# A new hand-made order for the first thirteen steps of a fused recurrent-attention and gated-FFN kernel

## The edit

`schedule` is gone. What each engine does up to and with step 12 (`FIRST = 13`) is written out call by call, in another order; from step 13 on a loop does what the generator did. For this, several helpers are cut in parts that can be placed apart (`vo`, `u` and `base` by half, `softplus` in Exp and Ln, `w_exp` in two times four heads, `gate` and `silu` by half, `decays` in two, `gate_softmax` and `gate_expand`). The amount of work is the same.

```diff
 GpSimd's queue and work
-    memset sg; x2 x3 x4 x5; wq0 wq1; idf, idh, rbx; wk0 wk1; ones_h, ab2; x6 x7 x8 x9; wal0 wal1;
-    memsets; x10 x11; wait s_qsb 1; wv0 wv1; wait s_qsb 6; wo0 wo1; ... wb0 wb1 in step 9
+    x2 x3 wq0 x4 wq1 x5; sg; wk0 wk1 x7 wal0 x6; idf, idh, rbx, ones_h, ab2, memsets; x9 wal1 x8;
+    wait s_qsb 6; wo0; x10; wait s_qsb 1; wv0 wv1 wo1; x11; mask(0) wst_round(0)
+    state_weights(0) mask(1) wb0 mask(2) mask(3) wb1 ...

 TensorE, head
-            xT(0)
-            xT(1)
-            xT(2)
-
-            xT(3)
-            for i in range(3):
-                q(i, 0)
-            xT(4)
-            for i in range(3):
-                q(i, 1)
-            xT(5)
-            q(3)
-            q(4)
-            q(5)
-            for i in range(HEAD):
-                k(i)
-                if i in (3, 5):
-                    xT(HEAD + i // 2 - 1)
...
-            for i, kb, c in schedule(NS + L):
...
+            xT(0)
+            q(0, 0)
+            xT(1)
+            rm(0)
+            xT(2)
+            q(1, 0)
+            q(0, 1)
+            q(1, 1)
+            xT(3)
+            q(2, 0)
+            q(2, 1)
+            xT(4)
+            q(3)
+            q(4)
+            k(0)
...
+            alpha(0)
+            rm(1)
+            xT(6)
+            alpha(1)
...
+            alpha(8)
+            k(8)
+            q(9)
+            back(1)
+            k(9)
+            vo(0, 0)
+            vo(0, 1)
...
+            alpha(9)
+            vo(5, 1)
+            xT(10)
...
+            q(10)
+            u(0, 0)
+            k(10)
+            back(3)
+            alpha(10)
+            base(0, 0)
...
 TensorE, steps 13 and on: the state product goes ahead of the mix
+            for i in range(FIRST, NS + L):
...
+                base(j, 0)
+                base(j, 1)
                 if i >= NS:
-                    chains(c)
-                if j >= 0:
-                    mix(j)
-                    if j % 2 == 1 and j // 2 < NP - 1:
-                        state(j // 2)
+                    chains(i)
+                if j % 2 == 1 and j // 2 < NP - 1:
+                    state(j // 2)
+                mix(j)

 state, because it no longer stands behind the mix
             def state(p):
 
+                e.wait_ge(s_ulo, 2 * p + 2)
+                e.wait_ge(s_uhi, 2 * p + 2)
                 e.wait_ge(s_eer, 2 * p + 2)

 VectorE, last ten steps (the drain): the gates' softmax goes behind w_sum and u_out
                 if i >= NS and i % 2 == 0 and (i - 4) // 2 < NP:
                     gate_max((i - 4) // 2)
-                    gate_softmax((i - 4) // 2)
...
                 w_sum(...)
                 u_out(j)
+                if i >= NS and i % 2 == 0 and (i - 4) // 2 < NP:
+                    gate_softmax((i - 4) // 2)
+                    gate_expand((i - 4) // 2)
```

More of the change, by code:

```diff
@@ L238, in build_nc, with load_w @@
         NCONST = 13
[L243 to L259, removed]
-        def pool_prog(e):
-            def load_w(name, src, dst, half):
+        def pool_prog(e):
+            def load_w(name, half):
+                src, dst = {"wq": (dwq, wq_h), "wk": (dwk, wk_h), "wal": (dwal, wal_h), "wv": (dwv, wv_h),
+                            "wo": (dwo, wo_h), "wb": (dwb, wb_h)}[name]
+                if name == "wv" and half == 0:
+                    e.wait_ge(s_qsb, 1)
+                if name == "wo" and half == 0:
+                    e.wait_ge(s_qsb, HEAD)
                 n = dst.shape[1] // 2
@@ L284, in pool_prog @@
[L284 to L294, removed]
@@ L358, in pool_prog @@
[L358 to L361, removed]
+            load_x(2)
+            load_x(3)
+            load_w("wq", 0)
+            load_x(4)
+            load_w("wq", 1)
+            load_x(5)
+            const_a()
+            load_w("wk", 0)
+            load_w("wk", 1)
+            load_x(7)
@@ new lines, in pool_prog @@
+            load_w("wal", 0)
+            load_x(6)
+            const_b()
+            const_c()
+            const_d()
+            load_x(9)
+            load_w("wal", 1)
+            load_x(8)
+            load_w("wo", 0)
+            load_x(10)
+            load_w("wv", 0)
+            load_w("wv", 1)
+            load_w("wo", 1)
+            load_x(11)
+            mask(0)
+            wst_round(0)
+            state_weights(0)
+            mask(1)
+            load_w("wb", 0)
+            mask(2)
@@ new lines, in pool_prog @@
+            mask(3)
+            load_w("wb", 1)
+            wst_round(1)
+            mask(4)
+            state_weights(1)
+            wst_round(2)
+            mask(5)
+            wst_round(3)
+            state_weights(2)
+            out_add(0)
+            wst_round(4)
+            mask(6)
+            state_weights(3)
+            mask(7)
+            state_weights(4)
+            out_add(1)
+            for i in range(FIRST, NS + L + 1):
+                if i - L - 1 < NS - 1:
+                    out_add(i - L - 1)
+                if i - 8 < NS:
+                    wst_round(i - 8)
+                if i % 2 == 0 and i // 2 - 2 < NP:
+                    state_weights(i // 2 - 2)
+                if i - 5 < NS:
+                    mask(i - 5)
@@ L480, in u @@
+            def u(j, hf):
                 if j == 0:
-                    e.wait_ge(s_voa, 8)
-                    e.wait_ge(s_vod, 8)
+                    e.wait_ge((s_voa, s_vod)[hf], 8)
                     e.wait_ge(s_lg, L)
                 else:
[L485 to L497, removed]
@@ L499, in base @@
-            def base(j):
+                    e.wait_ge((s_ulo, s_uhi)[hf], j)
+                if hf == 1:
+                    e.wait_ge(s_eal, min(j + L + 1, NS))
+                elif j // 2 > 0:
+                    e.wait_ge(s_ncf, j // 2)
+                for kk in range(KCH):
+                    if j == 0 and kk == 0:
+                        e.wait_ge((s_vod, s_voa)[hf], 8)
+                    co = kk * 1024 + hf * 512
+                    ins = e.matmul(bank[4 + hf][:], xnt(j, kk), wvo_h[:, co:co + 512],
+                                   start=(kk == 0), stop=(kk == KCH - 1))
@@ L501, in base @@
+                ins.then_inc((s_u0, s_u1)[hf], 1)
+            def base(j, hf):
                 i = j + L
                 go = (j // 2 % RG) * 256 + (j % 2) * 128
[L503 to L518, removed]
+                if i < NS:
+                    e.wait_ge((s_qsb, s_prod)[hf], i + 1)
+                elif j >= 1:
+                    e.wait_ge(s_tb, 2 * j - 1 + hf)
+                for kk in range(KCH):
+                    if j == 0 and hf == 0 and kk % 4 == 0:
+                        wait_w(e, "wb", kk // 4)
+                    co = kk * 1024 + hf * 512
+                    e.matmul(bank[6 + hf][:], xnt(j, kk), wb_h[:, co:co + 512],
+                             start=(kk == 0), stop=False)
+                e.wait_ge(s_g, j // 2 + 1)
+                if j == 0:
+                    e.wait_ge(s_lb, 1)
+                e.matmul(bank[6 + hf][:], gr_h[:, go:go + 128], lb2_h[:, hf * 512:(hf + 1) * 512],
+                         start=False, stop=True).then_inc(s_base, 1)
@@ new lines, in pe_prog @@
+            q(1, 0)
[8 more added lines that the diff above has]
+            k(0)
+            k(1)
+            k(2)
+            k(3)
+            xT(5)
+            k(4)
+            q(5)
+            k(5)
+            alpha(0)
+            rm(1)
+            xT(6)
+            alpha(1)
+            rm(2)
+            alpha(2)
+            rm(3)
+            rm(4)
+            alpha(3)
@@ new lines, in pe_prog @@
+            alpha(4)
+            rm(5)
+            ab_rows(0)
+            alpha(5)
+            xT(7)
+            q(6)
+            k(6)
+            xT(8)
+            rm(6)
+            alpha(6)
+            q(7)
+            k(7)
+            alpha(7)
+            back(0)
+            q(8)
+            ab_rows(1)
+            gates(0)
+            xT(9)
+            alpha(8)
[5 more added lines that the diff above has]
+            vo(0, 1)
@@ new lines, in pe_prog @@
+            vo(1, 0)
+            ab_rows(2)
+            gates(1)
+            rm(7)
+            vo(1, 1)
+            vo(2, 0)
+            rm(8)
+            vo(2, 1)
+            vo(3, 0)
+            vo(3, 1)
+            vo(4, 0)
+            vo(4, 1)
+            vo(5, 0)
+            alpha(9)
+            vo(5, 1)
+            xT(10)
+            vo(6, 0)
+            back(2)
+            rm(9)
+            vo(6, 1)
+            gates(2)
+            ab_rows(3)
+            vo(7, 0)
+            vo(7, 1)
@@ new lines, in pe_prog @@
+            q(10)
[4 more added lines that the diff above has]
+            base(0, 0)
+            gates(3)
+            u(0, 1)
+            base(0, 1)
+            ab_rows(4)
+            u(1, 0)
+            mix(0)
+            q(11)
+            alpha(11)
+            k(11)
+            rm(10)
+            u(1, 1)
+            base(1, 0)
```

(321 more changed lines are left out.)

432 lines of the change are left out of this document (194 added, 238 removed).

## The program it belongs to

```python
x: [16, 2048, 1024]
xn = layernorm(x)
# recurrent layer, H = 8 heads of 64, run over the sequence
q, k, v = xn @ Wq.T, xn @ Wk.T, xn @ Wv.T
b = (q * k).sum(-1) * SCALE                          # per head
a = -softplus(xn @ W_alpha.T + bias).sum(-1)         # per head
# ln_t = log(exp(a_t + ln_{t-1}) + exp(b_t)); state_t = exp(a_t) state_{t-1} + exp(b_t) v_t
# y_t = sum over heads of state_t / exp(ln_t)
s = y @ Wo.T
# FFN: base product, router over 8 experts, rank-8 updates weighted by softmax gates
g = silu(xn @ Wb.T + bb + 2 * sum_e gate_e * (xn @ A) @ B_e)
out = x + s * g
```

## Baseline

| | before |
|---|---|
| median of 3 runs | 536.57 us |
| profiled execution, its time | 536.95 us |
| profiled execution, span of the slowest core | 535.4 us |
| PE busy | 496.7 us (93%) |
| DVE busy | 375.9 us (70%) |
| ACT busy | 365.3 us (68%) |
| POOL busy | 172.4 us (32%) |
| DMA, mean of the 16 engines in 0 to 60 us | 0.89 to 1.03 busy |
| time waited by PE for the transposes of the first tiles | 19.0 us in 4 waits |

### One profiled run, no edit

How to read it: one execution, slowest core, us unless ns; L and a number is a source line. 1 busy time by engine, 2 the same in 40 slices (tenths; PEclk the granted TensorE clock), 3 DMA queues, 4 the chain that set the end, 5 groups by cost and what they waited for, 6 DMA issues and landing times.

```text
span 535.4 us, 10401 instructions; the slowest of 8 cores (529.0 to 535.4 us)
## 1 busy us (share of the span) xinstructions
PE 496.7 (93%) x2624; PEld 223.2 (42%) x2624; DVE 375.9 (70%) x755; ACT 365.3 (68%) x748; POOL 172.4 (32%) x167
## 2 busy tenths in 40 slices
PE   0598899999899999999999999999999999799996
PEld 0344344444344444444444444444444444334442
DVE  3848567666659787868787877879696547555544
ACT  2342644667678788787887878787876787969521
POOL 7110002133303333333333333424243233635322
PEclk9999899999899999999999999999999999989999
DMA  7999929833946767666757473747365542553332
GB/s 230 164 256 205 183 71 245 170 99 88 176 132 139 184 172 193 163 178 148 197 125 218 128 193 135 190 149 199 101 148 130 138 119 82 156 196 119 136 140 80
DMA packets 47745, 83.99 MB, mean 157 GB/s; under 512 B 29252, under 2 KB 29380, under 8 KB 46920
## 3 DMA queue, kind: packets, MB, share of 16 engines
q1 hardware_dynamic: 44520, 68.64, 47.3%
q0 software_dynamic: 3168, 14.68, 13.8%
HBM read 70.33 MB, written 16.91 MB: 163 GB/s over the span
## 4 chain that ended last, share of the span: by engine, by line
PE 75%; DVE 8%; issue 7%; ACT 6%; DMA 3%; DVEq 1%; ACTq 0%; SPq 0%
PE bank L380 27%; PE bank L512 19%; PE bank L495 19%; PE bank L544 3%; ACT pzb L746 2%; PE bank L517 2%; DMA xnt_h<-xn_h 2%; PE bank L532 2%; DVE st L823 1%; DVE st L824 1%; DMA xb<-x 1%; PE bank L554 1%; PE bank L452 1%; ACT al_sb L679 1%; DVE wstf L952 1%
## 5 line engine op out<-in xcount | busy, mean ns | idle before, releaser
L315 POOL TENSOR_TENSOR area<-area 128x1024 f32<-128x1024 f32 x31 | 73.1, 2358 | 253.3 <-DVE area L912 253.3
L512 PE MATMUL bank<-wb_h,xnt_h 128*128 128x512 bf16 x512 | 120.9, 379 | 0.0
L495 PE MATMUL bank<-wvo_h,xnt_h 128*128 128x512 bf16 x512 | 117.3, 382 | 0.4 <-ACT al_sb L679 0.4
L746 ACT ACTIVATE pzb<-pzb,bkc 128x128 f32<-128x128 f32 x256 | 109.9, 517 | 0.0
L495 PEld LDWEIGHTS bank<-wvo_h,xnt_h 128*128 128x128 bf16 x512 | 49.8, 99 | 57.2 <-issue 4.6
L512 PEld LDWEIGHTS bank<-wb_h,xnt_h 128*128 128x128 bf16 x512 | 48.4, 97 | 55.3
L340 POOL TENSOR_SCALAR_AFFINE_SELECT pzb<-pzb 128x1024 f32<-128x1024 f32 x32 | 63.6, 1988 | 20.0 <-DMA pzb<-pzs 20.0
L1038 DVE TENSOR_TENSOR area<-bank,bbc 128x512 f32<-128x512 f32 x64 | 43.7, 686 | 33.3 <-PE bank L517 32.9
L380 PE MATMUL bank<-wq_h,xnt_h 128*128 128x512 bf16 x256 | 62.5, 391 | 2.1 <-DMA xnt_h<-xn_h 2.0
L380 PE MATMUL bank<-wk_h,xnt_h 128*128 128x512 bf16 x256 | 60.6, 381 | 1.5 <-DVE q_sb L847 0.9
L380 PE MATMUL bank<-wal_h,xnt_h 128*128 128x512 bf16 x256 | 61.9, 385 | 0.0
(11 more groups left out here) (123 smaller groups left out, 621.0 us busy)
## 6 DMA issues: line engine op xcount, KB each, us to landing
pzb<-pzs SPq DMA_DIRECT2D x32, 512.0 KB, 5.0
area<-x SPq DMA_DIRECT2D x32, 512.0 KB, 3.4
out<-area SPq DMA_DIRECT2D x31, 512.0 KB, 6.0
xb<-x SPq DMA_DIRECT2D x22, 512.0 KB, 5.6
xb<-x POOLq DMA_DIRECT2D x4, 512.0 KB, 24.8
wv_h<-wv POOLq DMA_DIRECT2D x2, 1024.0 KB, 24.4
wo_h<-wo POOLq DMA_DIRECT2D x2, 1024.0 KB, 30.8
wb_h<-wb POOLq DMA_DIRECT2D x2, 1024.0 KB, 15.0
```

What stands on the lines that cost most here:

```text
L315: e.tensor_tensor(xr(j), xr(j), tb(j), op=ALU.add).then_inc(s_o, 1)
L495: ins = e.matmul(bank[4 + hf][:], xnt(j, kk), wvo_h[:, co:co + 512], start=(kk == 0), stop=(kk == KCH - 1))
L512: e.matmul(bank[6 + hf][:], xnt(j, kk), wb_h[:, co:co + 512], start=(kk == 0), stop=False)
L746: e.activation(out=t[:, :, h:h + 1], in_=t[:, :, h:h + 1], func=AF.Exp, bias=bkc[:, b + h:b + h + 1]).then_inc(s_wex, 1)
```

## A guess before measuring

The prediction took TensorE to bound the kernel from 185 us, where it put step 13's start. Its terms: 536.6 - 16 (head gaps) - 3 (drain) = 517.6 us; it predicted 517.5 us, range 508 to 531.

## On the chip

Run time went down by 2.9%.

The kernel takes 520.12 us (median of 4 runs, 519.66 to 520.38) against 535.83 us before (4 runs). The ratio of the runs is 0.9705, 95% interval 0.9678 to 0.9732: 2.95% faster, 15.7 us. In the profiled executions the slowest core's span is 518.7 us against 535.4 us, 16.7 us less. Over the eight cores the spans are 515.9 to 518.7 us against 529.0 to 535.4 us: the core in the middle gained 13.8 us, and the rest is that the slowest core stands out less.

The account below looks back on a forecast made before the run.

Parts of the forecast that it names:

- TensorE bounds the kernel, and only the head and the drain can give anything: Whole kernel: TensorE busy 99.98 of the 100 us from 300 on; new order of early steps cannot shorten that.
- Gaps of 32 us in the head, half of which would be filled, 16 us: Before step 13: some 32 us of TensorE gaps in 163 us, from short waits; half counted as gain, 16 us.
- It starts q at tile 0: Start of the kernel: the change starts q at tile 0; no separate size, part of the 16 us.
- It fills the gaps with matmuls that are ready: Steps before 13: no work removed, ready matmuls fill TensorE's gaps; part of the 16 us.
- VectorE and the loads will keep part of it: Before step 13: loads and VectorE, in a tighter schedule, keep part of the 32 us of gaps.
- Moving the gates' softmax in the drain, about 3 us: Drain: TensorE waits 4.1 us for u's copy, held behind the softmax on VectorE; moving it saves about 3 us.
- The state ahead of the mix changes nothing: Where TensorE is full, placing state ahead of mix changes nothing.
- The way to a slower kernel, that wv waits for the sixth copy of q and all lists stall behind it: Early steps: late loads stall all engines, vo starts some 8 us later, 543 us; chance of slower 0.07.
- the sum of 19 us: Whole kernel: 16 us from gaps before step 13 plus 3 us from the drain, taken off 536.6 us.

## Looking back

### Why the prediction was right or wrong

The measured outcome is 520.12 us, 15.7 us faster. The main cause is that TensorE, the engine that bounds the kernel, stands less: its time outside busy fell by 10.4 us, and the same 2624 matmuls show 6.3 us less busy time, about 4.9 us of it because the granted clock falls less behind waits (an estimate from its means, 0.989 and 0.998). That happened in two places, which runs took apart. With the old order of the first thirteen steps put back on all engines, and the rest left new, the kernel took 0.9869 of the time before instead of 0.9705, so the new head is worth 8.8 us. With one softmax put back on VectorE in the last ten steps, it took 0.9845, so this move is worth 7.5 us. Each of the two is known to about 2 us. What the head gives in the end is mostly that the first q starts 5.8 us earlier and that the new lists carry this lead to step 13.

**TensorE bounds the kernel, and only the head and the drain can give anything: right.** From step 13 to step 31 both traces take 253 us.

**Gaps of 32 us in the head, half of which would be filled, 16 us: wrong in size, and only partly right in mechanism.** The gaps were counted as 163 us between 22.03 and 185.22, less 131 us of work. But the block of matmuls at 185.22 us is step 14's. Step 13 starts at 171.09, as counting back from the last block of q, k and alpha shows (424.07 less 18 steps of 14.05 us), so the count should have given 149 - 131 = 18 us. And 131 us was too little work: TensorE is busy for 140.2 us of that stretch, part of it at the slower clock, and idle for 8.9. (The transpose at 22.03 us is the fourth tile's, not the third's, as the four waits at the start show.) The head gave 8.8 us, which is close to half of 18, but that is chance. Against the kernel with the old head, the new one reached step 13 7.5 us earlier in the traces. Of that, 5.8 us lie in the start of the first q, ahead of the stretch in which the gaps were counted. Inside the stretch 6.0 us were won up to tile 10's q and 4.3 given back up to tile 13's.

**It starts q at tile 0: right, and it is a load that sets it.** The first q starts at 16.1 us instead of 22.8 (21.9 in the new kernel with the old head), and waits 5.9 us for the first half of wq, which now stands in GpSimd's queue behind two tiles of x instead of four. With the old load order alone put back, q started at 19.05 us and the kernel took 0.9759 of the time before: 2.9 us, lost at the start and never made up.

**It fills the gaps with matmuls that are ready: right, but not gap by gap.** The prediction treated the gaps as if each could be closed for itself. With the new order only up to the end of tile 5's alpha and the old one after it, the kernel took 0.9860 of the time before; the other way round, 0.9868; with the old order of all thirteen steps, 0.9869. Either half of the new head alone is worth nothing. In the first case TensorE was 8 us ahead and lost 6.5 of them within 9 us. The mixed list has it stand there for two transposes and for the weights of the first pair of tiles, whose results come from VectorE and ScalarE. An engine that takes its instructions in order turns an early arrival into a wait, unless its own list has work ahead of that point.

**VectorE and the loads will keep part of it: right.** The loads keep the first q back by the 5.9 us for wq. For VectorE: TensorE's lead over the kernel with the old head was 11.8 us at tile 10's q (112.6 against 124.4 us) and 7.5 us at tile 13's. VectorE is busy for 51.5 of the 60 us from 100 to 160, against 43.7 with the old head. Giving steps 10 to 12 back their old order changed nothing (0.9703 of the time before), so it is not the order within them that holds TensorE up. In the new kernel 3.2 of the 4.2 us that TensorE waits there end with a result of VectorE. The likely cause is the chain of decays and weights, of which the new order has more left at that point; that was not shown by itself.

**Moving the gates' softmax in the drain, about 3 us: right in kind, less than half of its size.** The price took 3 of the 4.1 us that TensorE waited for the copy, in two waits, and nothing for the clock. Both waits go, and they are 4.7 us in the kernel with the softmax put back. And TensorE's clock falls behind the longer one: from 460 to 466 us the granted clock was 0.65 in that kernel, and it is 1.00 in the new kernel from 448 to 472 us. The 16 matmuls behind that wait took 6.18 us instead of 3.62, and the slower clock cost 2.8 us in all; 4.7 and 2.8 are the 7.5 us measured. The Trainium skill ("TensorE: Matmul & The Clock Gate", "What's actually happening") says that the default state of TensorE's clock is the throttled one and that activity releases it. The traces agree, with granted clocks of 0.56 to 0.78 in windows behind waits, though not behind each wait.

**What held the copy of u back** was more than the softmax. In the trace before, in the step with the longer wait, VectorE stood 1.69 us for ScalarE's Exp, and then two products that take 0.49 us together when they run alone took 2.27 us: the first ended at 467.52 us, just after GpSimd's mask, which had started in the same moment and ended at 467.45. The Trainium skill ("SBUF — State Buffer", "Who interferes with whom") says that a VectorE instruction with two inputs in SBUF contends with a GpSimd instruction that reads SBUF, and that what they share is locked for one of them at a time. The trace agrees: both inputs of these products lie in SBUF, the mask reads SBUF, and the product takes 2.07 us instead of 0.29 and ends with the mask. The records put the two starts 0.01 us apart, too close to say which came first.

**The state ahead of the mix changes nothing: right as far as it was measured.** All that is not the head brought 7.0 us, and the softmax alone accounts for 7.5, each known to about 2 us. The state's move was not run alone.

**The way to a slower kernel, that wv waits for the sixth copy of q and all lists stall behind it: did not happen.** The product Wv Wo started at 79.1 us instead of 93.7, and TensorE shows no wait for a load of wv or wo in either trace.

That the sum of 19 us came near the measured 15.7 is partly luck: a head that was priced 7 us too high was partly made up by a drain that was priced 4 us too low.

### What to carry to other kernels

In a kernel with engines that take their lists in order, price a new order by the whole stretch up to where the bounding engine is full again, and find that point by counting its steps back from one that is certain. Read the idle and the busy time of that stretch from the trace instead of taking a count of matmuls off its length: here the count left 32 us of gaps where 8.9 us were idle. A lead survives only if no instruction of its list comes before its inputs do; a half of a good order can be worth nothing. An earlier start is worth all of its length if the lists behind it can carry it. Look at the drain too: one short operation that waits, put ahead of the copy that the bounding engine needs, cost 7.5 us here, while the reordering of thirteen whole steps brought 8.8.

### What the runs showed of the hardware

A wait of TensorE can cost more than its length. Behind a wait of 2.0 us for a transposing load, eight matmuls of 512 columns that take 1.89 us took 3.17 us, and 3.57 us behind a row of waits of 6.1 us. In the drain, 16 such matmuls take 3.6 us behind a wait of 1.0 or 1.1 us, 4.78 us behind one of 3.06 us in the trace before (granted clock 0.72 from 468 to 474 us) and 6.18 us behind one of 3.59 us in the kernel with the softmax put back (0.65 from 460 to 466 us). But the length of the wait alone does not say whether that happens. The third alpha of the old order waits 2.45 us in the trace before, with 0.72 in 56 to 62 us, and 2.46 us in the kernel with the old order up to alpha(5), with 1.00 in the same window.

VectorE's product of two operands in SBUF stood beside GpSimd's mask for as long as that ran, 1.8 us more for a product of 0.3 us. This was so in two steps of the drain in the trace before, and in one step of it in every other kernel that was run, the new one included, where TensorE did not wait for it.
